# The last stage of a transformer block with routed experts: sums by TensorE in PSUM instead of by VectorE in SBUF

## The chip, the cores and the metric
The kernel runs on one core of one Trainium2 chip. The metric is device time in microseconds for the whole program; the kernel before took 817.37 us (median of 3 runs, 817.17 to 818.77).

## What is computed
The input `x` holds 32 sequences of 256 tokens with 128 numbers each (8,192 tokens, float32). In outline:

```python
x = layernorm(x + attention(x))            # 8 heads, 2 groups of keys and values, causal
n = layer_norm(x) * g1 + be1
x = x + n + (n @ mix_w + mix_b)            # x12 in the kernel
n = layer_norm(x) * g2 + be2
y = top-2 of 8 experts: gate * (silu(n @ w1[e] + b1[e]) @ w2[e] + b2[e])
out = layernorm(x + y_first + y_second)    # eps 1e-5, no scale, no shift
```

The last line is where this case takes place. For every token three rows of 128 numbers are added: `x12`, which has stayed in SBUF since the first stage, and the two gated expert outputs of the token, which the expert stage has scattered into a scratch tensor in HBM (`y_scratch`, called `y_t` when read). Then each row is normalized by its own mean and variance.

## The kernel before, in words
The program is written engine by engine: each engine has its own instruction list, in order, with explicit semaphores between them. There are three stages. In the first, attention, norms and routing run over 32 sequences. In the second, 71 blocks of 256 queued token rows pass through their expert: TensorE multiplies, ScalarE applies silu, VectorE adds the bias and gate, and GpSimd sends the rows to `y_scratch` with two indirect DMAs a block (L628). In the third, called the last stage below, 16 steps (`NB // 2`) each finish two sequences, that is `RT` = 4 tiles of 128 tokens, or a 128x512 piece.

`in_fours` writes out steps 0 to 3, puts steps 4 to 11 into a hardware loop of two rounds, and writes out steps 12 to 15. `Item.slot` is the step number modulo 4, `n(per, k)` is `per` times the step number plus `k`, and a wait on a value of zero or less is left out.

One step of the last stage goes through these engines, each with its own list:

- SyncE (L447 to L458) waits until all expert rows have landed, then loads `yv` for four steps ahead (two DMAs of 256 KB a step, L454) and stores the finished `o_sb` of a step (256 KB, L458). Its list has, for step i, the load of step i+3 and then the store of step i-1. The load waits until `yv`'s slot was read.
- VectorE adds `yv[0] + x12` into `acc1` (L1634), `acc1 + yv[1]` into `acc[slot]` (L1638), takes `bn_stats` of the four tiles (L1642) and `bn_aggr` of each (L1645), which gives mean and variance in `mv3`. Nothing in its list waits for GpSimd's result of the step just before.
- GpSimd makes the scale and the shift of the norm in four small instructions: `ve3` = variance + eps (L642), `r3` = `ve3` to the power -0.5 (L644), `mr3` = mean times `r3` (L646), `nb3` = -`mr3` (L648).
- ScalarE waits for all four and writes `o_sb` = `r3` * `acc` + `nb3`, one activation for each tile (L1174).
- TensorE has no work in the last stage. Its last instructions are the second matmuls of the last expert block (L998).

The eight PSUM banks are used in the first two stages; the last stage uses none.

Of the kernel before, what the change touches and what calls it, by code (L numbers as in the profile page):

```python
# [10 lines left out]
ALU = mybir.AluOpType  # L11
ACT = mybir.ActivationFunctionType
AX = mybir.AxisListType

P = 128
EPS = 1e-5
# [39 lines left out]
def wait(eng, sem, value):  # L56

    if not isinstance(value, int) or value > 0:
        eng.wait_ge(sem, value)


def wait_apart(eng, sem, value, apart):

    if not isinstance(value, int) or value > 0:
        eng.wait_ge(sem, value)
        eng.sem_inc(apart)


def in_fours(eng, count, step, before=1, after=1, first=1):

    for i in range(-before, 4 * first):
        step(Item(0, i, count))
    last = (count - 1) // 4
    if first < last:
        with eng.Fori(first, last) as j:
            for off in range(4):
                step(Item(j, off, count))
    for i in range(4 * last, count + after):
        step(Item(0, i, count))


def build(nc, x, wq, wk_down, wv_down, wk_up, wv_up, wo, g1, be1, mix_w, mix_b, g2, be2, router_w, w1, b1, w2, b2, out):
    NB, T, D = x.shape
# [12 lines left out]
    BLOCKS = 2 * TOKENS // BLOCK + EXPERTS - 1  # L96
# [7 lines left out]
    with ExitStack() as ctx:  # L104
# [4 lines left out]
        def sb(name, shape, dt=F32, part=None):  # L109
            return (part or stay).enter_context(nc.sbuf_tensor(name, shape, dt))  # L110

        def sem(name):
            return ctx.enter_context(nc.semaphore(name))
# [3 lines left out]
        bank = [X[:, i] for i in range(4)] + R  # L117


        ident = sb("ident", [P, P])  # L120
# [32 lines left out]
        x12 = sb("x12", [P, TILES, D])  # L153
# [47 lines left out]
        RT = 2 * QT  # L201
# [49 lines left out]
        dest = sb("dest", [P, 4, 2], U32)  # L251
        yb = sb("yb", [P, 4, 2, D])
        yv = sb("yv", [P, 4, 2, RT, D])
        acc1 = sb("acc1", [P, RT, D])
        acc = sb("acc", [P, 4, RT, D])
        st3 = sb("st3", [P, 2, RT, 6])
        mv3 = sb("mv3", [P, 4, RT, 2])
        ve3 = sb("ve3", [P, RT])
        r3 = sb("r3", [P, 4, RT])
        mr3 = sb("mr3", [P, RT])  # L260
        nb3 = sb("nb3", [P, 4, RT])
        o_sb = sb("o_sb", [P, 4, RT, D])

# [5 lines left out]
                 "plan_dve fold_pe fold_act fold_dve apart_pool apart_pe apart_dve apart_sp "  # L269
                 "xb_in0 xb_in1 xb_in2 xb_in3 t_done zt_done zt_lo_done w1_hi_moved up_done silu_done "  # L270
                 "down_done y_read y_scaled dest_done y_sent0 y_sent1 y_sent2 y_sent3 "
                 "yv_in0 yv_in1 yv_in2 yv_in3 fin_dve fin_pool fin_act o_out0 o_out1 o_out2 o_out3").split()
        S = {n: sem(n) for n in names}
        xq_in = [S["xq_in0"], S["xq_in1"]]
        xr_in = [S["xr_in0"], S["xr_in1"]]
# [2 lines left out]
        yv_in = [S[f"yv_in{i}"] for i in range(4)]  # L278
# [17 lines left out]
        silu_done, down_done, y_read, dest_done = (S[n] for n in "silu_done down_done y_read dest_done".split())  # L296
        y_scaled, zt_lo_done, w1_hi_moved = S["y_scaled"], S["zt_lo_done"], S["w1_hi_moved"]
        fold_pe, fold_act, fold_dve = S["fold_pe"], S["fold_act"], S["fold_dve"]
        fin_dve, fin_pool, fin_act = (S[n] for n in "fin_dve fin_pool fin_act".split())

        A_DVE, A_POOL, B_DVE, B_POOL = 5, 6, 6, 5

        R_DVE = 27
        FIN = 2 + 2 * RT
        QUEUED = 16 * 2 * RT
        PLAN = 15
        SET_DVE = 17
# [63 lines left out]
        def _(sp):  # L371
# [77 lines left out]
            def step(i):  # L449
                c, p = i.shift(3), i.shift(3).slot  # L450
                if c.exists():
                    wait(sp, fin_dve, c.n(FIN, 2 - 4 * FIN))
                    for k in range(2):
                        sp.dma_start(yv[:, p, k], y_t[c.n(1)][:, k]).then_inc(yv_in[p], 16)  # L454
                c, p = i.shift(-1), i.shift(-1).slot
                if c.exists():
                    wait(sp, fin_act, c.n(RT, RT))
                    sp.dma_start(pair_t[c.n(1)], o_sb[:, p]).then_inc(o_out[p], 16)  # L458
# [7 lines left out]
        def _(pool):  # L466
# [39 lines left out]
            def wait(eng, sem, value):  # L506
                wait_apart(eng, sem, value, S["apart_pool"])
# [96 lines left out]
            before, q0, q1, q2 = [LAST_PAIRS[0].shift(-1)] + LAST_PAIRS  # L604
# [30 lines left out]
            def step(i):  # L635
                c, p = i, i.slot
                if c.exists():
                    wait(pool, fin_dve, c.n(FIN, FIN))

                    wait(pool, fin_act, c.n(RT, -3 * RT))  # L640
                    wait(pool, fin_pool, c.n(4))
                    pool.tensor_scalar(ve3[:], mv3[:, p, :, 1], EPS, None, ALU.add, ALU.bypass).then_inc(fin_pool, 1)  # L642
                    wait(pool, fin_pool, c.n(4, 1))
                    pool.tensor_tensor(r3[:, p], ve3[:], half_neg[:, 0:RT], ALU.pow).then_inc(fin_pool, 1)  # L644
                    wait(pool, fin_pool, c.n(4, 2))
                    pool.tensor_tensor(mr3[:], mv3[:, p, :, 0], r3[:, p], ALU.mult).then_inc(fin_pool, 1)  # L646
                    wait(pool, fin_pool, c.n(4, 3))
                    pool.tensor_scalar(nb3[:, p], mr3[:], -1.0, None, ALU.mult, ALU.bypass).then_inc(fin_pool, 1)  # L648

            in_fours(pool, NB // 2, step, before=0, after=0)  # L650

# [2 lines left out]
        def _(pe):  # L654
# [357 lines left out]

            in_fours(pe, BLOCKS, step, before=2, after=1)


        @block.scalar
        def _(act):
# [150 lines left out]
            def step(i):  # L1168
                c, p = i, i.slot
                if c.exists():  # L1170
                    wait(act, fin_pool, c.n(4, 4))
                    wait(act, o_out[p], c.uses(ring=4) - 16)
                    for t in range(RT):
                        nc.scalar.activation(o_sb[:, p, t], acc[:, p, t], ACT.Identity, bias=nb3[:, p, t:t + 1],  # L1174
                                             scale=r3[:, p, t:t + 1]).then_inc(fin_act, 1)

            in_fours(act, NB // 2, step, before=0, after=0)
# [3 lines left out]
        def _(dve):  # L1181
            v = nc.vector
# [33 lines left out]
            def maxes(c, g):  # L1216
                if not c.exists():
                    return
                wait(dve, s_done, c.n(8, 4 * g + 4))
                wait(dve, sub_act, c.n(2, g))  # L1220
                v.tensor_reduce(negm[:, g, 1], X[:, :, 0:T], axis=AX.X, op=ALU.max, negate=True)  # L1221
                v.tensor_reduce(negm[:, g, 0], X[:, :, T:T + P], axis=AX.X, op=ALU.max, negate=True  # L1222
                                ).then_inc(max_done, 1)
# [18 lines left out]
            def latents(c):  # L1242
                if c.exists():
                    wait(dve, rec_in, c.n(64, 64))
                    wait(dve, wvo_done, c.n(1))
                    v.tensor_tensor(ylT[:], rec_bc[:], ys[:, c.parity, :, 0], ALU.mult).then_inc(yl_scaled, 1)
# [34 lines left out]
            def second_stats(c):  # L1281
                if c.exists():
                    wait(dve, b_pool, c.n(B_POOL, -1))
                    stats(x2[:, c.parity], st2, mv2, b_dve, lambda k: c.n(B_DVE, 2 + k))
# [88 lines left out]
            def step(b):  # L1373
                even = b.parity == 0
                maxes(b, 1)
                subtract(b, 1)
                second_stats(b.shift(-4))
                latents(b.shift(-2))
                if even:
                    route(b.pair_shift(-3), 2, 17)  # L1380
                else:
                    route(b.pair_shift(-3), 20, R_DVE)

                maxes(b.shift(1), 0)
                subtract(b.shift(1), 0)
                reciprocals(b.shift(-1))
                second_norm(b.shift(-3), b)
                first_norm(b.shift(-2), b)
                router(b.shift(-4), b)
                first_stats(b.shift(-2))  # L1390
                if even:
                    route(b.shift(1).pair_shift(-3), 17, 20)
                else:
                    route(b.shift(1).pair_shift(-3), 0, 2)
# [230 lines left out]
            in_fours(dve, BLOCKS, step, before=2, after=1)  # L1625


            def step(i):
                c, p = i, i.slot
                if not c.exists():  # L1630
                    return
                wait(dve, yv_in[p], c.uses(32, ring=4))
                wait(dve, fin_dve, c.n(FIN, 2 - FIN))
                v.tensor_tensor(acc1[:], yv[:, p, 0], x12[:, bass.ds(c.n(RT), RT), :], ALU.add).then_inc(fin_dve, 1)  # L1634

                wait(dve, fin_act, c.n(RT, -3 * RT))
                wait(dve, fin_dve, c.n(FIN, 1))
                v.tensor_tensor(acc[:, p], acc1[:], yv[:, p, 1], ALU.add).then_inc(fin_dve, 1)  # L1638
                wait(dve, fin_dve, c.n(FIN, 2))
                wait(dve, fin_pool, c.n(4, -12))  # L1640
                for t in range(RT):
                    v.bn_stats(st3[:, i.parity, t], acc[:, p, t]).then_inc(fin_dve, 1)  # L1642
                wait_apart(dve, fin_dve, c.n(FIN, 2 + RT), S["apart_dve"])
                for t in range(RT):
                    v.bn_aggr(mv3[:, p, t], st3[:, i.parity, t]).then_inc(fin_dve, 1)  # L1645

            in_fours(dve, NB // 2, step, before=0, after=0)


# [22 lines left out]
```

## Time and profile before

| | us |
|---|---|
| time before, median of 3 runs | 817.37 |
| the profiled execution's own time | 820.94 |
| its span, first to last instruction | 818.9 |
| PE busy | 693.3 |
| VectorE (DVE) busy | 618.4 |
| ScalarE (ACT) busy | 520.1 |
| GpSimd (POOL) busy | 480.6 |

The profile comes from one execution. The span is what its instructions cover; the execution's own time has 2.0 us around it. Busy times are sums over all three stages, so they don't say what limits a stage. In the 40 slices of the span, TensorE is idle in the last three, and there its granted clock reads 5 tenths of full speed:

```profile
PE   5789999999999999999998742999999999998000
PEclk9889999999999999999999555999999999999555
```

### The profile page before, as it was taken

Reading aid. Unit: us, or ns where it says so; the run is one execution under the profiler, and the core shown is the slowest. Engines: PE = TensorE matmul, PEld = TensorE weight load, DVE = VectorE, ACT = ScalarE, POOL = GpSimd, SP = SyncE. Lnnn points to the kernel's source line nnn. Section 1 sums busy time; section 2 is a strip of 40 time slices with the busy share of each in tenths; the row PEclk is TensorE's granted clock in tenths of the full one; section 3 lists DMA queues with packets and bytes.
Section 4 is the critical chain, followed back from the end, with each engine's and each line's share of the span. In section 5 each row is a group of like instructions: output and inputs, shape, how many; then the busy total and the mean of one; then the engine's idle time right before and its main releaser. Section 6 shows DMA issues by size and latency. Waiting matters only on the chain.

```text
span 818.9 us, 28673 instructions
## 1 busy us (share of the span) xinstructions
PE 693.3 (85%) x8227; PEld 615.5 (75%) x8228; DVE 618.4 (76%) x2179; ACT 520.1 (64%) x1289; POOL 480.6 (59%) x695
## 2 busy tenths in 40 slices
PE   5789999999999999999998742999999999998000
PEld 4577888888888788787886631999999999998000
DVE  2446788999998999999988865677777777776585
ACT  1457777777777777777775131766666666664155
POOL 2001535777777777777777664355555555556475
PEclk9889999999999999999999555999999999999555
DMA  5012324322122222212122113222222222221585
GB/s 136 14 35 59 113 63 116 110 77 76 48 73 62 62 59 64 72 51 73 50 62 66 55 40 106 68 76 78 70 77 77 72 73 72 68 81 44 175 265 176
DMA packets 78074, 65.84 MB, mean 80 GB/s; under 512 B 20019, under 2 KB 64542, under 8 KB 78008
## 3 DMA queue, kind: packets, MB, share of 16 engines
q1 hardware_dynamic: 69368, 47.95, 21.4%
q0 software_dynamic: 8640, 17.06, 6.4%
q8 instruction: 34, 0.56, 0.3%
q14 instruction: 32, 0.26, 0.1%
HBM read 41.04 MB, written 24.84 MB: 80 GB/s over the span
## 4 chain that ended last, share of the span: by engine, by line
PE 44%; POOL 28%; issue 18%; DVE 4%; POOLq 2%; ACT 2%; DMA 1%; SPq 0%; DVEq 0%; ACTq 0%
PE bank L998 15%; POOL queue_scratch L530 7%; PE scores L987 4%; PE scores L986 4%; PE scores L988 4%; POOL rs L540 3%; PE bank L727 3%; POOL r L548 2%; POOL r L644 2%; POOL x L569 2%; POOL x L576 2%; PE bank L974 2%; POOL x1c L579 2%; PE scores L702 2%; PE bank L742 1%
## 5 line engine op out<-in xcount | busy, mean ns | idle before, releaser
L628 POOL DMA_INDIRECT y_scratch<-yb,dest x142 | 138.0, 972 | 118.9 <-DVE gate_b L1600 93.9
L1155 ACT ACTIVATE hT<-scores,b_cur 128x256 f32<-128x256 f32 x284 | 111.2, 474 | 74.6 <-PE scores L988 73.6
L1034 ACT ACTIVATE probsT<-bank 128x512 f32<-128x512 f32 x192 | 113.3, 608 | 49.3 <-PE bank L727 49.3
L998 PE MATMUL bank<-w_sb,hT 128*128 x1136 | 138.3, 275 | 0.0
L998 PEld LDWEIGHTS bank<-w_sb,hT 128*128 128x128 f32 x1136 | 132.3, 192 | 0.0
L727 PE MATMUL bank<-ident,diff 128*128 128x128 f32 x768 | 118.3, 284 | 1.0 <-ACT ys L1060 1.0
L1221 DVE TENSOR_REDUCE negm<-scores 128x4 f32<-128x1024 f32 x64 | 78.2, 1222 | 34.9 <-PE scores L712 34.8
L727 PEld LDWEIGHTS bank<-ident,diff 128*128 128x128 f32 x768 | 84.7, 142 | 20.3 <-issue 12.5
L1044 ACT ACTIVATE diff<-scores,negm 128x256 f32<-128x256 f32 (+1 forms) x256 | 86.9, 432 | 6.5 <-DVE negm L1222 6.4
L986 PE MATMUL scores<-zT_hi,w_cur 128*128 128x256 f32 x284 | 86.3, 304 | 0.0
L987 PE MATMUL scores<-zT_lo,w_cur 128*128 128x256 f32 x284 | 80.5, 283 | 0.0
L988 PE MATMUL scores<-zT_hi,w_cur 128*128 128x256 f32 x284 | 80.1, 282 | 0.0
L530 POOL DMA_INDIRECT queue_scratch<-rows_all,slots x64 | 65.5, 1023 | 21.3 <-issue 20.0
L530 POOL DMA_INDIRECT queue_scratch<-stage,slots x64 | 65.7, 1026 | 20.6 <-issue 20.6
L565 POOL TENSOR_TENSOR cen<-a_sb,mv 128x256 f32<-128x256 f32 x29 | 18.0, 621 | 101.2 <-DVE mv L1267 95.5
L1606 DVE CAST w_cur<-w_sb 128x512 fp32r x71 | 32.2, 453 | 50.6 <-issue 30.2
L742 PE MATMUL bank<-probsT,v_sb 128*32 128x256 f32 (+1 forms) x1024 | 66.6, 332 | 1.5 <-DVE logits L1256 1.2
L746 PE MATMUL bank<-probsT,ones_col 128*32 128x256 f32 (+1 forms) x1024 | 65.0, 326 | 0.0
L702 PE MATMUL scores<-k_sb,q_sb 32*128 32x256 f32 x512 | 46.4, 430 | 14.3 <-ACT diff L1044 12.3
L1060 ACT COPY ys<-bank 128x512 f32<-128x512 f32 x64 | 38.6, 603 | 29.1 <-PE bank L746 28.2
L987 PEld LDWEIGHTS scores<-zT_lo,w_cur 128*128 128x128 f32 x284 | 54.7, 192 | 0.0
L986 PEld LDWEIGHTS scores<-zT_hi,w_cur 128*128 128x128 f32 x284 | 54.4, 192 | 0.2 <-ACT w_cur L1164 0.2
(226 smaller groups left out, 1700.5 us busy)
## 6 DMA issues: line engine op xcount, KB each, us to landing
xb<-queue_scratch SPq DMA_DIRECT2D x71, 132.0 KB, 2.1
rec_bc<-recips_scratch SPq DMA_DIRECT2D x128, 64.0 KB
yv<-y_scratch SPq DMA_DIRECT2D x32, 256.0 KB, 3.1
xq<-in_L_attn_x SPq DMA_DIRECT2D x32, 128.0 KB, 2.4
xr<-in_L_attn_x SPq DMA_DIRECT2D x32, 128.0 KB, 2.4
w_sb<-in_L_ffn_w SPq DMA_DIRECT2D x16, 256.0 KB, 3.2
out<-o_sb SPq DMA_DIRECT2D x16, 256.0 KB, 2.5
y_scratch<-yb,dest POOLq DMA_INDIRECT x142
```

What stands on the lines that cost most here:

```text
L530: pool.indirect_dma_start(out=queue_d, out_offset=bass.IndirectOffsetOnAxis(ap=slots[:, q.parity, k, t:t + 1], axis=0), in_=row, in_offset ...
L628: pool.indirect_dma_start(out=y_d, out_offset=bass.IndirectOffsetOnAxis(ap=dest[:, p, m:m + 1], axis=0), in_=yb[:, p, m, :], in_offset=Non ...
L727: ins = tr(o[:, r * P:(r + 1) * P], diff[:, g, r, at:at + P], ident[:])
L742: mm(o[LAT * r:LAT * (r + 1), at:T], v_sb[:, p, n, g, :], pt, start=first, stop=not first, skip_group_check=True)
L986: mm(o, hi, zT_hi[:, p], start=True, stop=False)
L987: mm(o, hi, zT_lo[:, p], start=False, stop=False)
L988: ins = mm(o, lo, zT_hi[:, p], start=False, stop=True)
L998: ins = mm(bank[4 + p][:, m * P:(m + 1) * P], hT[:, p, f, m * P:(m + 1) * P], w2_sb[:, bass.ds(e, 1), f, :].rearrange("p e d -> p (e d)"), ...
L1034: nc.scalar.activation(probsT[:, g, f].rearrange("p r k -> p (r k)"), ring(f"f{f}", g, c)[:], ACT.Exp).then_inc(exp_done, 1)
L1044: ins = nc.scalar.activation(diff[:, g, r, at:at + n], X[:, r, at:at + n], ACT.Identity, bias=negm[:, g, t, r:r + 1])
L1155: nc.scalar.activation(hT[:, p, f, :], bank[2 * p + f // 2][:, (f % 2) * BLOCK:(f % 2 + 1) * BLOCK], ACT.Silu, bias=b1_cur[:, p, f:f + 1]) ...
L1221: v.tensor_reduce(negm[:, g, 1], X[:, :, 0:T], axis=AX.X, op=ALU.max, negate=True)
```

## The change
TensorE makes the three-term sum. It multiplies the identity with `x12`, with `yv[0]` and with `yv[1]` and accumulates the three products in one PSUM bank (`bank[0]` to `bank[3]`, one for each slot). VectorE's two additions go, and `bn_stats` and ScalarE's activation read the bank. GpSimd keeps `ve3` and `r3`. `nb3` is made by VectorE in one instruction, in a new function `shift_of`, which VectorE calls for the step before, after it has waited for TensorE's sum of the present step and ahead of that step's `bn_stats`. The loads of `yv` wait for TensorE's reading (`fin_pe`).

```diff
@@ SyncE
-                    wait(sp, fin_dve, c.n(FIN, 2 - 4 * FIN))
+                    wait(sp, fin_pe, c.n(1, -3))
@@ GpSimd
                     wait(pool, fin_dve, c.n(FIN, FIN))
+                    pool.tensor_scalar(ve3[:], mv3[:, p, :, 1], EPS, None, ALU.add, ALU.bypass).then_inc(fin_pool, 1)
+                    wait(pool, fin_pool, c.n(2, 1))
                     wait(pool, fin_act, c.n(RT, -3 * RT))
-                    wait(pool, fin_pool, c.n(4))
-                    pool.tensor_scalar(ve3[:], mv3[:, p, :, 1], EPS, None, ALU.add, ALU.bypass).then_inc(fin_pool, 1)
-                    wait(pool, fin_pool, c.n(4, 1))
                     pool.tensor_tensor(r3[:, p], ve3[:], half_neg[:, 0:RT], ALU.pow).then_inc(fin_pool, 1)
-                    wait(pool, fin_pool, c.n(4, 2))
-                    pool.tensor_tensor(mr3[:], mv3[:, p, :, 0], r3[:, p], ALU.mult).then_inc(fin_pool, 1)
-                    wait(pool, fin_pool, c.n(4, 3))
-                    pool.tensor_scalar(nb3[:, p], mr3[:], -1.0, None, ALU.mult, ALU.bypass).then_inc(fin_pool, 1)
@@ TensorE
+            wait(pe, y_read, BLOCKS)
+            def step(i):
+                c, p = i, i.slot
+                if c.exists():
+                    o = bank[p]
+                    wait(pe, fin_act, c.n(RT, -3 * RT))
+                    mm(o, ident[:], x12[:, bass.ds(c.n(RT), RT), :].rearrange("p t d -> p (t d)"), start=True, stop=False)
+                    wait(pe, yv_in[p], c.uses(32, ring=4))
+                    mm(o, ident[:], yv[:, p, 0].rearrange("p t d -> p (t d)"), start=False, stop=False)
+                    mm(o, ident[:], yv[:, p, 1].rearrange("p t d -> p (t d)"), start=False, stop=True).then_inc(fin_pe, 1)
+            in_fours(pe, NB // 2, step, before=0, after=0)
@@ ScalarE
-                    wait(act, fin_pool, c.n(4, 4))
+                    wait(act, fin_shift, c.n(1, 1))
                     wait(act, o_out[p], c.uses(ring=4) - 16)
                     for t in range(RT):
-                        nc.scalar.activation(o_sb[:, p, t], acc[:, p, t], ACT.Identity, bias=nb3[:, p, t:t + 1],
+                        nc.scalar.activation(o_sb[:, p, t], bank[p][:, t * D:(t + 1) * D], ACT.Identity, bias=nb3[:, p, t:t + 1],
                                              scale=r3[:, p, t:t + 1]).then_inc(fin_act, 1)
@@ VectorE
+            def shift_of(c):
+                if c.exists():
+                    p = c.slot
+                    wait(dve, fin_pool, c.n(2, 2))
+                    v.scalar_tensor_tensor(nb3[:, p], mv3[:, p, :, 0], -1.0, r3[:, p], ALU.mult, ALU.mult
+                                           ).then_inc(fin_shift, 1)
             def step(i):
                 c, p = i, i.slot
                 if not c.exists():
+                    shift_of(c.shift(-1))
                     return
-                wait(dve, yv_in[p], c.uses(32, ring=4))
-                wait(dve, fin_dve, c.n(FIN, 2 - FIN))
-                v.tensor_tensor(acc1[:], yv[:, p, 0], x12[:, bass.ds(c.n(RT), RT), :], ALU.add).then_inc(fin_dve, 1)
-                wait(dve, fin_act, c.n(RT, -3 * RT))
-                wait(dve, fin_dve, c.n(FIN, 1))
-                v.tensor_tensor(acc[:, p], acc1[:], yv[:, p, 1], ALU.add).then_inc(fin_dve, 1)
-                wait(dve, fin_dve, c.n(FIN, 2))
-                wait(dve, fin_pool, c.n(4, -12))
+                wait(dve, fin_pe, c.n(1, 1))
+                shift_of(c.shift(-1))
                 for t in range(RT):
-                    v.bn_stats(st3[:, i.parity, t], acc[:, p, t]).then_inc(fin_dve, 1)
-                wait_apart(dve, fin_dve, c.n(FIN, 2 + RT), S["apart_dve"])
+                    v.bn_stats(st3[:, i.parity, t], bank[p][:, t * D:(t + 1) * D]).then_inc(fin_dve, 1)
+                wait_apart(dve, fin_dve, c.n(FIN, 0 + RT), S["apart_dve"])
+                wait_apart(dve, fin_shift, c.n(1, -3), S["apart_dve"])
                 for t in range(RT):
                     v.bn_aggr(mv3[:, p, t], st3[:, i.parity, t]).then_inc(fin_dve, 1)
-            in_fours(dve, NB // 2, step, before=0, after=0)
+            in_fours(dve, NB // 2, step, before=0, after=1)
```

The buffers `acc1`, `acc` and `mr3` go, and `FIN`, VectorE's count a step, falls from 10 to 8.

## Rows read from the trace of the kernel before

**Rows 1.** Busy time of each engine by stretch; columns: TensorE clock, DMA share, GB/s
```profile
777.00:789.00 12.00, 0.00 (x0) 0.00 (x0) 10.40 (x41) 6.59 (x16) 8.79 (x17) 0.50 0.86 260
```
**Rows 2.** Waits from 758 us on: total, times, longest
```profile
ACT o_sb L1174 <- POOL nb L648: 38.3, 16, 19.8
```
**Rows 3.** Timeline, first two steps: start, length, engine, line, operation, idle before
```profile
764.93 0.69 DVE L1634 TENSOR_TENSOR acc<-yv,x 128x512 f32<-128x512 f32 x1 [9.61 <-DMA yv<-y_scratch]
...
767.41 0.38 DVE L1645 BATCH_NORM_AGGREGATE mv<-st 128x2 f32<-128x6 f32 x4 [0.16 <-DVE st L1642]
...
767.99 0.48 POOL L642 TENSOR_SCALAR ve<-mv 128x4 f32<-128x4 f32 x1 [7.62 <-DVE mv L1645]
...
770.15 0.38 DVE L1645 BATCH_NORM_AGGREGATE mv<-st 128x2 f32<-128x6 f32 x4 [0.16 <-DVE st L1642]
```
**Rows 4.** Timeline, starts of steps 7 and 8 on GpSimd
```profile
789.18 0.53 POOL L642 TENSOR_SCALAR ve<-mv 128x4 f32<-128x4 f32 x1 [0.19 <-POOL nb L648]
...
792.76 0.23 POOL L642 TENSOR_SCALAR ve<-mv 128x4 f32<-128x4 f32 x1 [0.26 <-DVE st L1642]
```
**Rows 5.** Timeline, the last three steps
```profile
806.92 0.23 POOL L642 TENSOR_SCALAR ve<-mv 128x4 f32<-128x4 f32 x1 [0.19 <-POOL nb L648]
807.33 1.04 POOL L644 TENSOR_TENSOR r<-ve,half_neg 128x4 f32<-128x4 f32 x1 [0.18 <-POOL ve L642]
...
808.93 0.61 POOL L648 TENSOR_SCALAR nb<-mr 128x4 f32<-128x4 f32 x1 [0.20 <-POOL mr L646]
809.48 0.87 DVE L1642 BATCH_NORM_STATS2 st<-acc 128x6 f32<-128x128 f32 x4
...
809.73 0.23 POOL L642 TENSOR_SCALAR ve<-mv 128x4 f32<-128x4 f32 x1 [0.19 <-POOL nb L648]
...
810.51 0.38 DVE L1645 BATCH_NORM_AGGREGATE mv<-st 128x2 f32<-128x6 f32 x4 [0.16 <-DVE st L1642]
...
814.46 1.65 ACT L1174 ACTIVATE o_sb<-acc,nb,r 128x128 f32<-128x128 f32 x4 [0.80 <-POOL nb L648]
```
**Rows 6.** Timeline at the end of the first stage: a shift made by VectorE
```profile
480.01 0.72 POOL L596 TENSOR_TENSOR r<-ve,half_neg 128x2 f32<-128x2 f32 x1 [0.90 <-DVE ve L1429]
480.76 0.16 DVE L1435 SCALAR_TENSOR_TENSOR nb<-mv,r 128x2 f32<-128x2 f32 x1 [1.04 <-POOL r L596]
480.84 0.36 DVE L1443 SCALAR_TENSOR_TENSOR logits<-bank,r,rb 128x8 f32<-128x8 f32 x2
...
480.96 0.88 ACT L1119 ACTIVATE rows_all<-x,nb,r 128x128 f32<-128x128 f32 x2 [1.36 <-DVE nb L1435]
```
**Rows 7.** Groups of instructions by line, shapes apart: busy, mean ns, idle before
```profile
L1616 DVE TENSOR_TENSOR yb<-bank,b_bc 128x256 f32<-128x256 f32 x71 | 30.2, 425 | 15.1 <-issue 11.2 <-PE bank L998 2.1
...
L1412 DVE TENSOR_TENSOR x<-x 128x256 f32<-128x256 f32 x4 | 1.7, 422 | 0.1
```
**Rows 8.** Timeline of TensorE: 256-column float32 matmuls, two records each
```profile
30.04 1.91 PE L768 MATMUL bank<-xT,wk_rep 128*128 128x256 f32 x4
...
31.75 1.18 PE L778 MATMUL bank<-xT,absq 128*128 128x256 f32 x4
...
409.72 1.03 PE L768 MATMUL bank<-xT,wk_rep 128*128 128x256 f32 x4
410.58 0.59 PE L778 MATMUL bank<-xT,absq 128*128 128x256 f32 x2
```
**Rows 9.** Busy time by stretch; first pair PE, then PEld, DVE, ACT, POOL, clock
```profile
54.00:56.00 2.00, 0.92 (x10) 0.72 (x14) 0.13 (x1) 1.63 (x6) 0.00 (x0) 0.98 0.06 8
56.00:58.00 2.00, 2.00 (x35) 1.91 (x30) 0.87 (x1) 0.00 (x0) 0.00 (x0) 0.50 0.24 66
...
508.00:512.00 4.00, 3.55 (x16) 2.91 (x15) 1.88 (x9) 3.21 (x6) 0.00 (x0) 0.50 0.37 103
512.00:516.00 4.00, 4.00 (x31) 4.00 (x31) 1.65 (x9) 4.00 (x12) 0.00 (x0) 0.83 0.14 34
```
**Rows 10.** DMA issues: KB each, median us from issue to landing
```profile
yv<-y_scratch SPq DMA_DIRECT2D x32, 256.0 KB, 3.1
```

More of the change, by code:

```diff
@@ L253, in build @@
         yv = sb("yv", [P, 4, 2, RT, D])
-        acc1 = sb("acc1", [P, RT, D])
-        acc = sb("acc", [P, 4, RT, D])
         st3 = sb("st3", [P, 2, RT, 6])
@@ L259, in build @@
         r3 = sb("r3", [P, 4, RT])
-        mr3 = sb("mr3", [P, RT])
         nb3 = sb("nb3", [P, 4, RT])
@@ L271, in build @@
                  "down_done y_read y_scaled dest_done y_sent0 y_sent1 y_sent2 y_sent3 "
-                 "yv_in0 yv_in1 yv_in2 yv_in3 fin_dve fin_pool fin_act o_out0 o_out1 o_out2 o_out3").split()
+                 "yv_in0 yv_in1 yv_in2 yv_in3 fin_pe fin_dve fin_shift fin_pool fin_act o_out0 o_out1 o_out2 o_out3").split()
         S = {n: sem(n) for n in names}
@@ L298, in build @@
         fold_pe, fold_act, fold_dve = S["fold_pe"], S["fold_act"], S["fold_dve"]
-        fin_dve, fin_pool, fin_act = (S[n] for n in "fin_dve fin_pool fin_act".split())
+        fin_pe, fin_dve, fin_shift, fin_pool, fin_act = (
+            S[n] for n in "fin_pe fin_dve fin_shift fin_pool fin_act".split())
         A_DVE, A_POOL, B_DVE, B_POOL = 5, 6, 6, 5
         R_DVE = 27
-        FIN = 2 + 2 * RT
+        FIN = 0 + 2 * RT
         QUEUED = 16 * 2 * RT
```

## The prediction
> **What bounds the kernel now.** I read by stage first, because the sums of busy time mix three stages and the change touches only the last, from 761 us to the end. The view by stretch of 12 us in the middle of that stage shows no engine full: VectorE 10.40, GpSimd 8.79, ScalarE 6.59, TensorE nothing, its clock at half, and the DMA engines at 0.86 [rows 1]. So the bound has to be looked for in an order of waits. The list of waits says that ScalarE waits 38.3 us in all for GpSimd's `nb3`, 16 times [rows 2]. The timeline shows the beat: GpSimd's `ve3` starts at 806.92 and 809.73, so a step is 2.81 us, and it is filled by four dependent instructions with a gap of nearly 0.2 us ahead of each [rows 5]. GpSimd's chain sets the beat. VectorE runs beside it and is ahead by more than a step: its `mv3` of step 15 is ready at 810.51 + 0.38 = 810.89, when GpSimd is still at step 14. From `mv3` of step 1 (770.15 + 0.38 = 770.53) to that of step 15 are 40.36 us, 2.88 a step; the 0.07 over 2.81 are single delays, the largest of them 792.76 - 789.18 = 3.58 us between steps 7 and 8 [rows 3 to 5]. The reader should see two things here: the bound engine has only small work, and no engine waits for a result that itself waits for that engine. The four engines form a line, not a ring.
>
> **The change, part by part.**
>
> *VectorE's additions.* Two of about 0.69 us a step go, 32 in all. VectorE is off the beat, so this gives nothing by itself. Its remaining work is four `bn_stats` (0.87), a gap of 0.16 and four `bn_aggr` (0.38) [rows 3, 5].
>
> *GpSimd.* `mr3` and `nb3` go. What is left from `mv3` is 0.20 of handover (767.41 + 0.38 = 767.79 to 767.99) [rows 3], 0.23 for `ve3`, a gap of 0.18 and 1.04 for the power: 807.33 - 806.92 = 0.41 from start to start, and 1.04 [rows 5]. That is 1.65 us. GpSimd alone would now allow a beat of about 1.6 in place of 2.81.
>
> *The shift on VectorE, and where it stands.* This is the step that decides. `shift_of(c-1)` comes ahead of the `bn_stats` of c, and it waits for the power of c-1. VectorE's list is in order, so these `bn_stats` are queued behind it, and GpSimd's power of c waits for them. What was a line is now a ring: `bn_aggr`(c-1), `ve3`, power, shift, `bn_stats`(c), `bn_aggr`(c). No lead of TensorE shortens it. Its handovers can be read where the first stage ends, in the same form: power ends at 480.73, VectorE's `nb` starts at 480.76, so 0.03; the next VectorE instruction starts 0.08 after it; `nb` takes 0.16 and ScalarE starts at 480.96, 0.04 after its end [rows 6]. The ring by these rows is 0.20 + 0.23 + 0.18 + 1.04 + 0.03 + 0.08 + 0.87 + 0.16 + 0.38 = 3.17 us.
>
> *Two additions to it.* `bn_stats` now reads PSUM, which no row of before shows. From below: a 256-wide VectorE addition with a PSUM operand takes 425 ns and one from SBUF alone 422 [rows 7], 3 ns each, 0.01 us for four. From above: small instructions with and without PSUM stand at 0.36 for two that overlap against 0.16 for one [rows 6]; even if the whole 0.06 by which such a one may be longer (0.22 against 0.16, taking 0.14 from start to start) came four times, it would be 0.24. I take 0.05, near the first, whose shape is nearer. The second wait with its semaphore count ahead of `bn_aggr` is an instruction that no row has alone; between 0 and the 0.16 that such a wait shows now with the write ahead of it, I take 0.08, half of that. Beat: 3.17 + 0.05 + 0.08 = 3.30 us.
>
> On reading PSUM a rule speaks against the change: the Trainium skill's "VectorE: DVE Perf Modes", section "The TRN2 errata — SBUF-src ops pay a fixed extra latency per instruction", gives VectorE 58 cycles of fixed cost from SBUF and 120 from PSUM at 0.96 GHz. By it four `bn_stats` would be 0.26 us longer if nothing overlapped, the ring 3.51 and the end some 3 us later; by the 3 ns of [rows 7] it is nothing. I go by the rows.
>
> *TensorE.* Three float32 products of 512 columns a step. At the full clock four records of 256 columns take 410.58 - 409.72 = 0.86 us; at half the clock 31.75 - 30.04 = 1.71 [rows 8]. A 256-column product is two records, so a 512-column product is worth four: 0.86 or 1.71, and a step 2.57 or 5.13 us. Warm it fits under 3.30, cold it does not. The clock is at half in this stage [rows 1], and TensorE can't start its second product before `yv` lands at 764.93 [rows 3]. It took up work earlier at about 508.4 (3.55 us busy in 508 to 512) with the clock at half, and 512 to 516 reads 0.83 of full, which puts the rise at about 513.4, 5 us later [rows 9]. The same here gives: sum of step 0 at 764.93 + 2 x 1.71 = 768.35; of step 1, with 1.5 us cold (0.75 worth) and 1.82 warm, at about 771.7. Later sums keep ahead of the ring, since four banks let TensorE lead. From below, with the clock full at once, the sum of step 0 is there at 766.6, and then the ring holds `mv3` of step 1: 766.6 + 0.1 + 1.5 + 1.65 + 0.1 + 1.5 = 771.5, 1.9 us before the 773.4 found below; from above, cold throughout step 1, its sum comes at 768.35 + 5.13 = 773.5, 1.8 us late.
>
> *ScalarE.* It reads PSUM; 1.65 us for four [rows 5] is well under the beat. Only its last step is on the path. From below it may lose a few tenths; I keep 1.65.
>
> *Loads and stores.* SyncE's list holds the load for step i+3 ahead of the store of i-1, as before. The load of step k is queued behind the store of step k-5, which waits for ScalarE; it then has four beats, 13 us, for the 3.1 us of landing [rows 10] and two products. Hidden; if that cover went, TensorE's lead of up to three steps would go first. The DMA share falls from 0.86 [rows 1] to 0.86 x 2.81 / 3.30 = 0.73.
>
> **The sum.** In the trace's time: sum of step 1 at 771.7; handover 0.07 and shift 0.08; `bn_stats` to `bn_aggr` 0.87 + 0.05 + 0.16 + 0.08 + 0.38 = 1.54, so `mv3` of step 1 at 773.4, against 770.53 before: 2.9 us late. Then 14 x 3.30 = 46.2, and 0.8 for single delays at the rounds of the hardware loop like that of [rows 4] (between 0 and 2): 820.4, against 810.89. The tail is 1.65 + 0.03 + 0.16 + 0.04 + 1.65 = 3.5 to ScalarE's end, 823.9, against 814.46 + 1.65 = 816.11; this tail is 1.7 shorter than before since GpSimd no longer lags. The last store and the close keep their 2.8 (818.9 - 816.11). Span 826.7, which is 7.8 more than 818.9. The profiled execution would go from 820.94 to 828.7; the median of the runs lies 3.6 lower, and from it: 817.37 + 7.8 = 825.2 us.
>
> **The rivals.**
>
> *The shift's wait is as I say, but the ring is longer.* PSUM reads and register work cost their upper ends: 3.17 + 0.24 + 0.16 = 3.57 a step, 3.8 us more, 829.0; with 2 us of single delays 830.2. For it: VectorE's and GpSimd's delays are now in one ring, where before each was covered by the other's lead. Against it: [rows 7].
>
> *TensorE sets the beat, because its clock doesn't hold.* After 0.92 us of work in a stretch of 2 us the clock fell to half while TensorE was busy [rows 9]; here it would be busy 2.57 of 3.30. If it stays cold: 768.35 + 15 x 5.13 = 845.3, and with 0.1, 1.5, 3.5 and 2.8 the span is 853.2: 34 us more, 851.7. If it is cold half the time, it makes a sum in 1 / (0.5/2.57 + 0.5/5.13) = 3.42 us, 0.12 over the ring: 14 x 0.12 = 1.7 us more, 826.9. Against the first: being cold makes TensorE busy without a pause, and that is how the clock rose at 513.4 [rows 9]. [...]
>
> *Not slower: GpSimd's two instructions become short when VectorE is quiet.* VectorE now stands still while GpSimd works, and `nb3` took 0.61 beside a busy VectorE [rows 5]. If `ve3` and the power shrank likewise, the ring would shorten. Start and delays cost 2.9 + 0.8 and the tail gives 1.7, so the ring must be under (40.36 - 2.0) / 14 = 2.74 us for no loss; the power would have to take about 0.5 in place of 1.04, which gives 817.4, and at 0.3 the kernel gains 2.8: 814.6. Against it: with VectorE idle around it the power for 2 columns took 0.72 [rows 6], and 1.04 is what 4 columns would want beside that.
>
> **How the numbers follow.** What a measurement can tell from no change is about 0.2%, 1.6 us. Chances: the ring near 3.3, 0.70; the longer ring, 0.15; TensorE half the time cold, 0.06; cold throughout, 0.03; not slower, 0.06 (0.03 faster, 0.03 same). The forecast's own low end is a ring of 3.17, no single delays and ScalarE 0.3 shorter: 825.2 - 1.8 - 0.8 - 0.3 = 822.3. The range goes from 821.0 to 831.5, which takes in the longer ring and the half cold TensorE. Slower by over 0.2%: 0.94.
>
> **What would show it.** In the trace of after, VectorE's idle time ahead of the shift ends with GpSimd's power in nearly every step, about 1.7 us each; `mv3` to `mv3` is 3.3; GpSimd waits for `mv3` and no longer for itself; TensorE is busy some 80% from about 772 on at full clock and waits for ScalarE's reads. I am wrong if the beat is below 3.1 or above 3.6, if the releaser of `bn_stats` is TensorE past step 2, or if the granted clock is at half beyond 775.

## The result

The changed kernel took 830.33 us (median of 4 runs, 828.55 to 831.71) against 818.07 before: 1.4% slower, ratio 1.0141, 95% interval 1.0117 to 1.0164. Measured a second time beside the experiments it had 827.44 and a ratio of 1.0104 (1.0082 to 1.0126). The forecast was 825.2 in a range of 821.0 to 831.5: the median lies in the range, 1.2 us under its upper end and 5.1 us over the forecast.

The profiled execution took 828.55 us and its span is 826.6. That is 7.7 over the span of before, and the forecast had 7.8, but the closeness is partly luck. The first `yv` landed at 764.93 in the profile of before [rows 3] and at 763.15 in this one: the two stages ahead ran 1.8 us shorter. That much they vary from one execution to the next (761.1 to 766.1 us in the profiles below), whatever stands in the last stage. From this landing to ScalarE's last end the last stage has 51.2 us before and 60.6 after. It is 9.4 us longer, where the forecast had 7.8.

The page of after in its 40 slices: TensorE now works in the last stage and its clock is back at full there.

```profile
PE   5789999999999999999996644999999999995982
PEclk9999999999999999999998556999999999998997
```

The list of waits of after, from 758 us on (who waited, for what: total us, times, longest). GpSimd no longer waits for itself ahead of `ve3`, it waits for VectorE's `mv3`; VectorE waits for GpSimd's power 16 times, and for TensorE's sum just once, at the start. The 13.5 us on `yv` are the wait of TensorE's weight loads: 10.0 of them are the start, for which every engine waits, and no VectorE instruction waited for the other 3.5.

```profile
POOL ve L638 <- DVE mv L1654: 38.6, 16, 10.1
DVE nb L1639 <- POOL r L641: 29.5, 16, 2.2
PEld scores L1017 <- DMA yv<-y_scratch: 13.5, 9, 10.0
DVE st L1650 <- PE scores L1018: 13.5, 1, 13.5
```

The timeline of after (start, length, engine, line, operation, idle before and its releaser), first the start of the stage, then one step inside the hardware loop, and the last `mv3` and ScalarE's last four:

```profile
763.15 2.08 PE L1017 MATMUL scores<-yv,ident 128*128 128x512 f32 x2 [9.17 <-DMA yv<-y_scratch]
...
766.97 0.89 DVE L1650 BATCH_NORM_STATS2 st<-scores 128x6 f32<-128x128 f32 x4 [13.52 <-PE scores L1018]
...
768.02 0.38 DVE L1654 BATCH_NORM_AGGREGATE mv<-st 128x2 f32<-128x6 f32 x4 [0.15 <-DVE st L1650]
...
768.60 0.24 POOL L638 TENSOR_SCALAR ve<-mv 128x4 f32<-128x4 f32 x1 [10.09 <-DVE mv L1654]
...
769.02 1.04 POOL L641 TENSOR_TENSOR r<-ve,half_neg 128x4 f32<-128x4 f32 x1 [0.18 <-POOL ve L638]
...
770.18 0.16 DVE L1639 SCALAR_TENSOR_TENSOR nb<-mv,r 128x4 f32<-128x4 f32 x1 [1.78 <-POOL r L641]
770.26 0.89 DVE L1650 BATCH_NORM_STATS2 st<-scores 128x6 f32<-128x128 f32 x4
...
771.30 0.38 DVE L1654 BATCH_NORM_AGGREGATE mv<-st 128x2 f32<-128x6 f32 x4 [0.15 <-DVE st L1650]
...
797.34 0.88 DVE L1650 BATCH_NORM_STATS2 st<-scores 128x6 f32<-128x128 f32 x4
...
798.56 0.38 DVE L1654 BATCH_NORM_AGGREGATE mv<-st 128x2 f32<-128x6 f32 x4 [0.34 <-DVE st L1650]
...
799.13 0.22 POOL L638 TENSOR_SCALAR ve<-mv 128x4 f32<-128x4 f32 x1 [1.91 <-DVE mv L1654]
...
799.70 1.03 POOL L641 TENSOR_TENSOR r<-ve,half_neg 128x4 f32<-128x4 f32 x1 [0.34 <-POOL ve L638]
...
800.76 0.16 DVE L1639 SCALAR_TENSOR_TENSOR nb<-mv,r 128x4 f32<-128x4 f32 x1 [1.82 <-POOL r L641]
...
819.95 0.38 DVE L1654 BATCH_NORM_AGGREGATE mv<-st 128x2 f32<-128x6 f32 x4 [0.26 <-DVE st L1650]
...
821.03 1.03 POOL L641 TENSOR_TENSOR r<-ve,half_neg 128x4 f32<-128x4 f32 x1 [0.28 <-POOL ve L638]
...
822.28 1.50 ACT L1181 ACTIVATE o_sb<-scores,nb,r 128x128 f32<-128x128 f32 x4 [1.86 <-DVE nb L1639]
```

The reader should see the ring: within a step each row follows on the one before it, twice a step the work passes to the other engine, and VectorE stands idle for 1.8 us of every step with a sum ready in PSUM. From `mv3` of step 1 (771.68) to that of step 15 (820.33) are 48.65 us, 3.475 a step, against 2.88 before [rows 3, 5]. Two gaps grow from step 4 on: ahead of `bn_aggr` 0.15 in the first steps, 0.34 in most steps of the loop and 0.26 in the last four, ahead of the power 0.18, 0.34 and 0.28. In the first four steps the waits that stand there are left out, because their value is zero or less.

### The profile page after: what moved, and what is told of

Read it like the earlier page. It is cut to its first block, busy times and chain, and to the rows that moved or that the text cites. A ratio compares the mean times of both kernels' runs of the same rounds, so it can differ in the third digit from the quotient of the medians.

```text
span 826.6 us, 28745 instructions
## 1 busy us (share of the span) xinstructions
PE 738.0 (89%) x8323; PEld 632.0 (76%) x8324; DVE 598.6 (72%) x2163; ACT 517.9 (63%) x1289; POOL 466.7 (56%) x663
## 4 chain that ended last, share of the span: by engine, by line
PE 50%; POOL 17%; issue 15%; DVE 9%; DMA 3%; ACT 2%; POOLq 1%; SPq 1%; DVEq 0%; ACTq 0%
PE bank L991 15%; POOL queue_scratch L528 4%; PE bank L720 4%; PE scores L979 4%; PE scores L980 4%; PE scores L981 4%; PE scores L695 2%; PE bank L735 2%; PE bank L967 2%; POOL r L641 2%; PE bank L739 2%; POOL rs L538 2%; DVE st L1650 2%; PE bank L761 2%; PE bank L771 2%
## 5 line engine op out<-in xcount | busy, mean ns | idle before, releaser
L695 PE MATMUL scores<-k_sb,q_sb 32*128 32x256 f32 x512 | 46.7, 433 | 13.5 <-ACT diff L1051 11.5
L1181 ACT ACTIVATE o_sb<-scores,nb,r 128x128 f32<-128x128 f32 x64 | 24.1, 456 | 50.2 <-DVE nb L1639 50.2
```

## The experiments

Medians of two kernels differ by 2 to 3 us from one set of executions to the next, and the first landing of `yv` lies between 761.1 and 766.1 us in the profiles. So beside the ratios, each with its 95% interval, I compare two lengths of the profiled executions: the stage (first landing of `yv`, or the start of the operation that waited for it, to ScalarE's last end) and the beat (`mv3` of step 1 to that of step 15, divided by 14).

| kernel | median us | ratio to before | stage us | beat us |
|---|---|---|---|---|
| before | 819.0 | 1 | 51.2 | 2.88 |
| changed | 827.44 | 1.0104 (1.0082 to 1.0126) | 60.7 | 3.475 |
| late shift | 815.41 | 0.9958 (0.9939 to 0.9977) | 48.4 | 2.60 |
| changed without two waits | 824.52 | 1.0078 (1.0055 to 1.0102) | 56.9 | 3.22 |
| late shift without two waits | 817.07 | 0.9981 (0.9959 to 1.0003) | 48.0 | 2.62 |
| before with the ring alone | 831.25 | 1.0154 (1.0130 to 1.0177) | 64.5 | 3.87 |
| changed, warm TensorE | 826.69 | 1.0082 (1.0063 to 1.0101) | 58.9 | 3.48 |
| late shift, warm TensorE | 813.58 | 0.9925 (0.9910 to 0.9940) | 46.0 | 2.61 |
| late shift, two products | 816.55 | 0.9968 (0.9952 to 0.9984) | 46.7 | 2.55 |
| before with a late shift | 818.78 | 0.9992 (0.9971 to 1.0013) | 50.4 | 2.94 |
| late shift, warm TensorE, again | 813.90 | 0.9932 (0.9910 to 0.9954) | 46.3 | 2.63 |
| late shift, warm, without two waits | 814.12 | 0.9933 (0.9910 to 0.9957) | 45.8 | 2.60 |

**The changed kernel again.** No edit.

> The changed kernel once more, as the measure for the others and to see how much of the 12 us between the medians lies in the last stage. Theory: the last stage alone costs 9.5 us (from the first landing of yv to ScalarE's end, 60.6 us against 51.2), so some 827 us and a ratio of 1.0115; what is over that is a difference of the stages before it from run to run. Rival: the last stage has a second, longer form (TensorE's clock rising late, or the ring at 3.6), which a second profile would show as a stage of 62 us or more; then 830 us, ratio 1.015.

Stage 60.7 us and beat 3.475, as in the first profile. There is no second, longer form of the stage in two profiles, and 8.5 us between the medians agree with 9.4 in the stage within the interval. The chain of work that ended last, from 790 to 800 us of this run, is the ring. ("issue" is time without a wait that the profile shows; `POOLq` and `DVEq` are the engines' own sequencers, here at their wait, count and loop lines.)

```profile
by line: POOL r L641 31.1%; DVE st L1650 24.9%; issue 19.3%; DVE mv L1654 11.2%; POOL ve L638 7.1%; POOLq L65 2.3%; DVE nb L1639 1.9%; POOLq L66 1.5%; DVEq L66 1.3%; DVEq L65 0.8%; POOLq L75 0.3%
```

**The shift behind `bn_aggr`.**

```diff
                 wait(dve, fin_pe, c.n(1, 1))
-                shift_of(c.shift(-1))
...
                     v.bn_aggr(mv3[:, p, t], st3[:, i.parity, t]).then_inc(fin_dve, 1)
+                shift_of(c.shift(-1))
```

> Only the place of the shift is changed: VectorE makes it for step c-1 behind bn_aggr of c, not ahead of bn_stats of c (ve3 gets four buffers for it). Ring theory: bn_stats no longer waits for the power of the step before, so the ring is cut and TensorE's 2.57 us a step is next. Step 1 to 15 take 14 x 2.6 = 36.4 in place of 48.6, so about 12 us less than the changed kernel: 815 us, some 2 to 4 us under the kernel before. Rival, the ring does not matter and the beat is set by PSUM reads, by waits or by TensorE: no change, 827 to 830. Rival, transfers: DMA engines at 0.75 of a 3.44 us beat need 2.6 us themselves; if they can't fill up, the beat stays above 2.8 and the gain is below 9 us.

12 us less than the changed kernel, and faster than the kernel before. The list of waits has turned: VectorE waits for TensorE in all 16 steps, and `bn_stats` to `bn_stats` is 796.32 - 793.74 = 2.58, TensorE's 2.57 (the row of the waits, then the timeline of this run):

```profile
DVE st L1649 <- PE scores L1018: 29.0, 16, 13.4
```
```profile
793.74 0.89 DVE L1649 BATCH_NORM_STATS2 st<-scores 128x6 f32<-128x128 f32 x4 [0.93 <-PE scores L1018]
...
794.97 0.38 DVE L1653 BATCH_NORM_AGGREGATE mv<-st 128x2 f32<-128x6 f32 x4 [0.34 <-DVE st L1649]
795.26 0.13 DVE L1639 SCALAR_TENSOR_TENSOR nb<-mv,r 128x4 f32<-128x4 f32 x1
796.32 0.89 DVE L1649 BATCH_NORM_STATS2 st<-scores 128x6 f32<-128x128 f32 x4 [0.92 <-PE scores L1018]
```

The same instructions, the same PSUM reads and the same waits, in another order: the ring theory holds, its rivals fall. The edit also gives `ve3` four buffers (not shown); they are needed since the power of the step before no longer has to be done when `ve3` is written.

**Without two satisfied waits**, in the ring and with the late shift.

```diff
-                wait_apart(dve, fin_shift, c.n(1, -3), S["apart_dve"])
...
                     wait(pool, fin_pool, c.n(2, 1))
-                    wait(pool, fin_act, c.n(RT, -3 * RT))
```

> Order as in the changed kernel, but the two waits that are satisfied already by others are taken out: VectorE's wait on fin_shift ahead of bn_aggr and GpSimd's wait on fin_act ahead of the power. Theory: these two stretch the ring from step 4 on (from 3.25 to about 3.45 us; in the first four steps neither is there), so the beat goes to 3.25 to 3.28 throughout and the kernel gains 11 x 0.2 = 2.2 us, to some 826. Rival: the longer beat from step 4 on comes from transfers or from TensorE at work beside it; then nothing changes, within 0.5 us.

> Late shift and no satisfied waits together. Theory: with the ring cut, the two waits are off the path (GpSimd needs 2.1 of 2.6 us, VectorE 2.0), so this is the same as the late shift alone within 0.7 us, about 815. Rival: the waits still count, since VectorE's or GpSimd's list and not TensorE is next; then 1.5 to 2.5 us less than the late shift.

The two waits are not alike: `wait_apart` on VectorE writes a wait and a separate semaphore count, `wait` on GpSimd a wait alone.

In the ring the stage is 3.7 us shorter, more than the 2.2 expected, and the medians differ by 2.9. Added up over the steps, the two gaps make 3.2 us of this; the rest are single delays, 0.7 us in the changed kernel and 0.3 here. The steps inside the loop read, in the timeline of the ring without the waits:

```profile
790.42 0.16 DVE L1638 SCALAR_TENSOR_TENSOR nb<-mv,r 128x4 f32<-128x4 f32 x1 [1.66 <-POOL r L640]
790.50 0.88 DVE L1649 BATCH_NORM_STATS2 st<-scores 128x6 f32<-128x128 f32 x4
...
791.53 0.38 DVE L1652 BATCH_NORM_AGGREGATE mv<-st 128x2 f32<-128x6 f32 x4
...
792.10 0.23 POOL L638 TENSOR_SCALAR ve<-mv 128x4 f32<-128x4 f32 x1 [1.72 <-DVE mv L1652]
...
792.51 1.04 POOL L640 TENSOR_TENSOR r<-ve,half_neg 128x4 f32<-128x4 f32 x1 [0.18 <-POOL ve L638]
```

That is 0.08 + 0.88 + 0.15 + 0.38 + 0.19 + 0.41 + 1.04 + 0.03 = 3.16 us, the 3.17 that the prediction added up from rows of before. The loop of the changed kernel has 0.19 more ahead of `bn_aggr` and 0.16 more ahead of the power, 3.51. In the fourth step of each round of the loop it is 0.11 and 0.10 more, as where the steps are written out. With the late shift the stage changes by 0.4 us, as expected for waits off the path. The medians (817.07 against 815.41) go the other way; since the stage shows nothing of it, I put that down to the spread of the stages ahead, and no further run shows it.

**The ring alone, on the kernel before.** Sums stay on VectorE, TensorE stays idle.

```diff
-                wait(dve, fin_pool, c.n(4, -12))
+                shift_of(c.shift(-1))
                 for t in range(RT):
                     v.bn_stats(st3[:, i.parity, t], acc[:, p, t]).then_inc(fin_dve, 1)
...
-                    pool.tensor_tensor(mr3[:], mv3[:, p, :, 0], r3[:, p], ALU.mult).then_inc(fin_pool, 1)
-                    pool.tensor_scalar(nb3[:, p], mr3[:], -1.0, None, ALU.mult, ALU.bypass).then_inc(fin_pool, 1)
```

> One part of the change alone, on the kernel before: VectorE still makes both sums in SBUF and TensorE stays idle, but mr3 and nb3 are taken from GpSimd and the shift of step c-1 is made by VectorE ahead of bn_stats of c, as in the changed kernel. Ring theory: the place of the shift costs without TensorE or PSUM; the additions (1.4 us) stand beside GpSimd's power and are hidden. Ring 3.2 to 3.5 (GpSimd's instructions may be longer beside the additions), against 2.88: 14 x 0.3 to 0.6, less 1.7 of tail: 821 to 826 where the kernel before has 819. Rival, that PSUM and TensorE cause the loss: GpSimd has two instructions fewer, VectorE at 2.8 is next, and the kernel gains 1 to 3 us: 816 to 818.

831.25 us: the loss needs neither TensorE nor PSUM, and the rival is out. It is larger than the 821 to 826 expected. Timeline of this run:

```profile
791.17 0.38 DVE L1649 BATCH_NORM_AGGREGATE mv<-st 128x2 f32<-128x6 f32 x4 [0.15 <-DVE st L1646]
791.98 0.69 DVE L1638 TENSOR_TENSOR acc<-yv,x 128x512 f32<-128x512 f32 x1 [0.43 <-DVE mv L1649]
792.00 0.76 POOL L642 TENSOR_SCALAR ve<-mv 128x4 f32<-128x4 f32 x1 [1.96 <-ACT o_sb L1170]
...
792.94 1.35 POOL L644 TENSOR_TENSOR r<-ve,half_neg 128x4 f32<-128x4 f32 x1 [0.18 <-POOL ve L642]
...
794.32 0.16 DVE L1628 SCALAR_TENSOR_TENSOR nb<-mv,r 128x4 f32<-128x4 f32 x1 [0.92 <-POOL r L644]
```

Beside VectorE's additions the power takes 1.35 and not 1.03. In the two steps of the same run where no addition was running when it started it took 1.04 and 1.03. The three waits that this version has ahead of `ve3` stretch the handover from `mv3` to 0.45 here (791.55 to 792.00) and to 0.52 in six of the eight loop steps, where one wait leaves 0.19. These two make the usual step 3.75 us; the one shown has single delays besides (`ve3` 0.76, otherwise 0.23 in the loop). The releaser ACT in the row is only the last event ahead of it; the value that is waited for belongs to the step four earlier.

**A warm TensorE**, in the ring and with the late shift (and this once more).

```diff
             wait(pe, y_read, BLOCKS)
+            for _ in range(9):
+                mm(bank[4][:], ident[:], x12[:, 0:RT, :].rearrange("p t d -> p (t d)"), start=True, stop=True)
```

> The changed kernel with nine extra products of 512 columns on TensorE into a bank that nobody reads, between its last expert block and the first landing of yv, so that the clock is at full when the first sum is due. They are no part of the result. Theory: sum of step 0 comes 1.7 to 1.9 us earlier and the ring starts that much earlier, its beat unchanged at 3.44: 1.9 us less, 825.5 if the changed kernel has 827.4. Rival: the ring waits for something else at its start, or the extra products disturb the last scatters; no gain.

> The late shift with the same nine extra products. TensorE sets the beat here, so the whole of the cold start is on the path: from the first yv product to the second step's sum 6.9 us were measured, warm it would be 1.71 + 2.57 = 4.3. So 2.2 to 2.6 us less than the late shift alone: 813, ratio to the kernel before 0.993. Rival: the transfers, already at 0.8 of the DMA engines' time, then are next and keep 1 us or more of it.

> Late shift and warm TensorE once more, beside the next one: 813.6, ratio to the kernel before 0.9925 as measured first; rival, the first value was a lucky one and it is within 1 us of the late shift alone.

The start is on the path in both, and TensorE's half clock is its cause. In the ring the stage shrinks by 1.8 us at the same beat. With the late shift it shrinks by 2.4, and the kernel has 813.58 and 813.90 us in two measurements: about 5 us less than before, ratios 0.9925 and 0.9932. The view by stretch (busy time of PE, PEld, DVE, ACT, POOL, then TensorE's clock, DMA share, GB/s), first of the late shift, then of the same with the extra products:

```profile
766.00:770.00 4.00, 3.92 (x5) 1.85 (x6) 0.10 (x1) 0.00 (x0) 0.00 (x0) 0.50 0.98 340
770.00:774.00 4.00, 4.00 (x9) 1.67 (x8) 2.02 (x12) 0.00 (x0) 1.28 (x2) 0.87 0.44 151
```
```profile
762.00:766.00 4.00, 4.00 (x11) 1.81 (x10) 1.60 (x10) 0.00 (x0) 1.10 (x2) 1.00 1.03 382
```

**Late shift, warm, and without the two waits.**

> Late shift, warm TensorE and the two satisfied waits taken out. Theory: TensorE's 2.57 us and the transfers set the beat, so the waits cost nothing but in the last step (0.3 us): 813.3, no difference that can be told. Rival: 1 us or more less, if waits delay ScalarE and with it SyncE's loads.

814.12 us, ratio 0.9933 (0.9910 to 0.9957), stage 45.8: no difference, as expected.

**Late shift with two products**, the product of `x12` left out.

> The late shift with the product of x12 left out, so x12 is not in the sum. TensorE has 1.71 us a step in place of 2.57. It shows what is next under TensorE. If TensorE's 2.57 is the bound of the late shift, the beat falls to what the DMA engines allow: 0.86 x 2.81 = 2.42 us by the profile of before, for 768 KB a step, so 14 x 0.15 = 2 us less, 813. Rival: GpSimd with ve3, power and handovers (2.1) or VectorE (2.0) sets it and transfers keep up: beat 2.1, 6 us less. Rival: no change, then TensorE was not the bound of the late shift.

The beat fell only from 2.60 to 2.55 and the median not at all, though the stage is 1.7 us shorter. So right under TensorE lie the transfers: TensorE waits for `yv` in the middle of the stage too, and the DMA engines are full. The waits and one stretch of this run:

```profile
PE scores L1016 <- DMA yv<-y_scratch: 18.4, 8, 10.8
```
```profile
776.00:788.00 12.00, 8.75 (x18) 3.20 (x19) 5.53 (x38) 6.67 (x18) 5.59 (x9) 1.00 0.99 315
```

The 2.42 that I had worked out for the transfers from a share of 0.86 was too low by 0.13.

**A late shift on the kernel before**, sums still on VectorE.

> The kernel before with mr3 and nb3 taken from GpSimd and the shift made by VectorE behind bn_aggr of the next step: sums still by VectorE in SBUF, TensorE idle, no ring. It tells what the sums on TensorE are worth once the ring is cut. VectorE's list is full in the steady steps of before: 0.76 + 0.73 + 1.03 + 0.30 = 2.82 us from start to start with no wait on another engine. Theory: VectorE was at its own limit as GpSimd was, so with the shift it has 2.95 a step and the relief of GpSimd gives only the shorter tail: 14 x 0.1 - 1.7, within 1 us of the kernel before, and 3 to 4 us over the late shift with sums on TensorE. Rival: GpSimd alone set the beat and its port or contention slowed VectorE; then VectorE gets faster with it, 2.6 us a step, 815 to 816, as with TensorE's sums.

818.78 us beside 819.01, beat 2.94, stage 0.8 us shorter: nothing gained. The reason can be read in the kernel before, in four rows of VectorE that I had not looked at closely enough (timeline of before):

```profile
805.18 0.66 DVE L1634 TENSOR_TENSOR acc<-yv,x 128x512 f32<-128x512 f32 x1
...
805.94 0.69 DVE L1638 TENSOR_TENSOR acc<-acc,yv 128x512 f32<-128x512 f32 x1
...
806.67 0.87 DVE L1642 BATCH_NORM_STATS2 st<-acc 128x6 f32<-128x128 f32 x4
...
807.70 0.38 DVE L1645 BATCH_NORM_AGGREGATE mv<-st 128x2 f32<-128x6 f32 x4 [0.16 <-DVE st L1642]
```

The next addition starts at 808.00, so VectorE too had 2.82 us a step with no wait on another engine. With the relief on GpSimd alone, VectorE stays at its limit.

The four combinations side by side, as stages of one or two profiles each: sums on VectorE, no ring 50.4, with the ring 64.5; sums on TensorE, with the ring 60.6, no ring 48.4. The ring costs 12 to 14 us, the move of the sums gains 2 to 4.

## Why the prediction was right or wrong

**The ring.** The step that decided was the place of `shift_of`, and it was read rightly from the order of VectorE's list and the rows of the handover [rows 6]. Of its terms, GpSimd's 0.23, 0.18 and 1.04, the shift's 0.08 and VectorE's 0.87, 0.16 and 0.38 came out within 0.03 wherever the extra waits are absent. In the loop of the run without the two waits the whole sum holds, 3.16. The handover from the power to the shift was 0.03 in the loop, but 0.11 in most steps that are written out (769.02 + 1.04 = 770.06 to 770.18 above), which makes 0.5 us in all.

**The beat was too low: 3.30 a step, and 46.2 + 0.8 for 14, where 48.65 were measured.** The term that failed is the second wait, taken as 0.08. It is 0.11 in the steps written out and 0.19 in the loop. And one wait was left out of the sum altogether: `wait(pool, fin_act, ...)`, which the diff moves to between `ve3` and the power, at 0.10 and 0.16. Both stand in the ring. Over the 14 beats the two gaps make 3.1 us, where the forecast had 14 x 0.08 = 1.1: 2.0 too little. (The run without them has beats that are (3.475 - 3.216) x 14 = 3.6 us shorter, 0.4 of it fewer single delays.) The handover to the shift adds 0.5. About 0.8 of that was made good by terms that were too high, above all PSUM reads, which leaves the 1.65 us by which the 14 beats were short. None of the three signs of being wrong came, but 3.475 is nearer to the 3.57 of the longer ring, which had a chance of 0.15, than to the 3.30 that had 0.70: half of that rival's cause came true, the register work of the waits, and the other half, PSUM reads, didn't.

**"VectorE is off the beat, so this gives nothing by itself"** was wrong. VectorE's list was full at 2.82, as GpSimd's chain was. GpSimd's lag behind `mv3`, from which I took that VectorE ran ahead, was also misread: it is not more than a step but 1.65 us (`mv3` of step 14 ready at 808.08, `ve3` at 809.73), it was built up in the first four steps and then stayed, which is what two engines with the same beat do. It did not change the sum for this kernel, because the ring replaced both, but it misleads about what to mend. GpSimd's two instructions alone give nothing, as the late shift on the kernel before shows; both parts together allow 2.6. What the additions alone would give no run shows, but the trace of before speaks for more than nothing: `nb3` takes 0.61 when it starts beside an addition [rows 5], and 0.24 when VectorE is done, and GpSimd's step is then 812.17 - 809.73 = 2.44 us and not 2.81 (timeline of before):

```profile
811.75 0.24 POOL L648 TENSOR_SCALAR nb<-mr 128x4 f32<-128x4 f32 x1 [0.20 <-POOL mr L646]
...
812.17 0.23 POOL L642 TENSOR_SCALAR ve<-mv 128x4 f32<-128x4 f32 x1 [0.19 <-POOL nb L648]
```

By these rows it is an estimate that the sums on TensorE, with all four instructions left on GpSimd and no `shift_of`, would already run at TensorE's 2.57. That simplest version was not tried.

**Reading PSUM** was taken as 0.05 for four. The groups by line have a mean of 281 ns for `bn_stats` from SBUF before and 285 from PSUM after, and four take 0.87 and 0.89:

```profile
L1650 DVE BATCH_NORM_STATS2 st<-scores 128x6 f32<-128x128 f32 x64 | 14.2, 285 | 13.5 <-PE scores L1018 13.5
```

The measured 0.02 is close to the lower bound of [rows 7]. The Trainium skill's "VectorE: DVE Perf Modes", section "The TRN2 errata — SBUF-src ops pay a fixed extra latency per instruction", gives a larger fixed cost from PSUM than from SBUF, and the estimate worked out from its figures was 0.26. This trace does not bear that out for `bn_stats`.

**TensorE's start** came out as forecast at its end, though not in its parts. `mv3` of step 1 was to be 8.5 us after the landing (773.4 - 764.93) and was (771.68 - 763.15). Inside that the sum of step 0 came 3.8 us after the landing and not 3.4, and the clock rose sooner: 764 to 768 reads 0.59 (below), which puts the rise near 767.3, 4.1 us after the work began and not 4.9. The two did not show in `mv3` of step 1 because the ring and not TensorE already held it. The moment of the rise is one value of one profile: in the late shift's, above, 770 to 774 reads 0.87, which puts it 5.0 us after the work began. The price of the cold start, 1.9 us in the ring, was 1.8 by the run with a warm TensorE.

**The rival of a clock that doesn't hold** did not come. Once it had risen, the views by stretch of after read full speed as long as TensorE worked, here with TensorE 12.70 us of 15 busy:

```profile
764.00:768.00 4.00, 4.00 (x7) 1.68 (x6) 0.89 (x4) 0.00 (x0) 0.00 (x0) 0.59 0.76 280
...
790.00:805.00 15.00, 12.70 (x28) 4.50 (x26) 6.11 (x41) 6.54 (x18) 5.37 (x9) 1.00 0.76 230
```

The swing that "A second HAM failure mode: psum-queue depth-cycling" in the Trainium skill's "TensorE: Matmul & The Clock Gate" describes is not in this trace, though TensorE goes round four banks with idle gaps of up to 0.7 us. In the late shift with two products they reach 1.9 us, and the clock still reads 1.00 (the timeline of that run, then its view by stretch):

```profile
794.08 1.10 PE L1016 MATMUL scores<-yv,ident 128*128 128x512 f32 x2 [1.87 <-DMA yv<-y_scratch]
```
```profile
788.00:800.00 12.00, 8.22 (x18) 2.90 (x17) 5.49 (x39) 6.02 (x16) 5.17 (x9) 1.00 0.90 291
```

In the changed kernel the row of 790 to 805 has the DMA share at 0.76, forecast as 0.73.

**The tail** was forecast as 3.5 from the last `mv3` and is 823.78 - 820.33 = 3.45: ScalarE is 0.15 shorter from PSUM and the wait ahead of the power takes that back. **The rival on the other side**, GpSimd's instructions becoming short beside a quiet VectorE, fell: the power took 1.03. GpSimd's instructions do depend on VectorE's, but it is the additions that matter, and the 1.04 of [rows 5] was read where the power starts beside `bn_stats`, so it was the short value already. When it starts beside an addition it takes 1.35.

## What to carry to other kernels

Before an engine in an ordered list is given a result to finish that another engine has just started from its own output, ask what stands behind that instruction: if it is the producer of the next such output, a pipeline has become a ring, and its beat is the sum of both engines' work and handovers, not the larger one. Place the late half one piece of work further down the list; here this one move of a line, with four buffers for `ve3`, turned 1% slower into 0.4% faster, and warm matmuls during a known wait made it 0.7%. When a stage is worked out, add each engine's own list from start to start as well as the chain of waits: two engines at the same beat look like one bound.

## What was not expected of the hardware

A wait that is satisfied already is not free. On GpSimd one took 0.10 us where steps are written out with constants, and 0.16 in the hardware loop, where its value is computed. The ring alone shows it again: from `mv3` to `ve3` are 0.20 us with one wait, 0.29 with two, 0.38 with three written out and 0.52 with three in the loop. VectorE's, a wait with a separate semaphore count, took 0.11 and 0.19. In the fourth step of each round of the loop the two cost only 0.11 and 0.10, and why is open. Both together made 3.2 us of the stage. GpSimd's power of 128x4 took 1.03 to 1.04 us when it started beside an idle VectorE or its `bn_stats`, and 1.31 on the mean in the kernel with the ring alone, where all but two of its sixteen start beside an addition in SBUF. The groups by line of that kernel:

```profile
L644 POOL TENSOR_TENSOR r<-ve,half_neg 128x4 f32<-128x4 f32 x16 | 21.0, 1310 | 2.9 <-POOL ve L642 2.9
```
